# Scores and A times V in 64-row tiles, with the two row halves in two PSUM banks

## The edit

Each matmul of the scores and of A times V is made as two, one for partitions 0 to 63 and one for partitions 64 to 127. Each has 64 moving columns in place of 128, and writes its own PSUM bank: bank index is now the row half, and the columns of a bank run over both quarters of the round. The products that are left out were those with the zero blocks between the two halves. Since a bank now holds parts of both quarters, scores and attention are made for a round at once, with one semaphore increment at the end of it, and the waits follow (`s_ps`, `av_ps` count rounds). The copy into pt writes another order of blocks, and ScalarE's copy of the attention's output (`attention_out`) takes a row half of the round, reads PSUM in order and writes at a stride over heads. GpSimd's spread changes as VectorE's does, and the calls change from two quarters to one round. K's path, the softmax, the projections and all DMAs are the same.

```diff
@@ -122,7 +122,7 @@
         mx = sb("mx", [P, 2, 32])
         inv = sb("inv", [P, 2, 32])
         weights = sb("weights", [P, 2, 2, 512])
-        pt = sb("pt", [P, 2, G, OCT, P])
+        pt = sb("pt", [P, 2, 2 * OCT * G // 2, P])
         ot = sb("ot", [P, 2, H, P])
         oc = sb("oc", [P, G, C, P])
         aff_o = sb("aff_o", [P, SC, F])
@@ -261,7 +261,7 @@
                 if r == 0:
                     sp.wait_ge(s["zeroed"], 1)
                 else:
-                    sp.wait_ge(s["s_ps"], 2 * r)
+                    sp.wait_ge(s["s_ps"], r)
                 for g in range(G):
                     kd_dma(sp, r, g).then_inc(s["kd_landed"], DMA)
@@ -428,19 +428,23 @@
                                                 start=(i == 0 and a == d), stop=(i == C - 1 and a == 1))
                 last.then_inc(s["proj_ps"], 1)
-            def scores(q):
-                k = q % Q
-                pe.wait_ge(s["kd_landed"], (q // 2 + 1) * G * DMA)
-                if q >= 2:
-                    pe.wait_ge(s["shifted"], q - 1)
-                for u in range(OCT):
-                    for pair in range(4):
-                        tok = QT * k + 8 * u + 2 * pair
-                        last = nc.tensor.matmul(
-                            ps_s[32 * pair:32 * pair + 32, q % 2, P * u:P * u + P],
-                            kt[:, tok:tok + 2, :].rearrange("p t h -> p (t h)"),
-                            kd[:, :, PAIRS * (q % 2) + 4 * u + pair, :], start=True, stop=True)
+            def scores(r):
+                pe.wait_ge(s["kd_landed"], (r + 1) * G * DMA)
+                if r > 0:
+                    pe.wait_ge(s["shifted"], 2 * r)
+                for q in (2 * r, 2 * r + 1):
+                    for u in range(OCT):
+                        for pair in range(4):
+                            tok = QT * (q % Q) + 8 * u + 2 * pair
+                            column = 64 * (OCT * (q % 2) + u)
+                            for half in range(2):
+                                rows = slice(64 * half, 64 * half + 64)
+                                last = nc.tensor.matmul(
+                                    ps_s[32 * pair:32 * pair + 32, half, column:column + 64],
+                                    kt[rows, tok:tok + 2, :].rearrange("p t h -> p (t h)"),
+                                    kd[rows, 2 * half:2 * half + 2, PAIRS * (q % 2) + 4 * u + pair, :],
+                                    start=True, stop=True)
                 last.then_inc(s["s_ps"], 1)
             def values(q):
@@ -454,22 +458,27 @@
                                                kt[:, tok:tok + 8, :].rearrange("p t h -> p (t h)"), ident)
                 last.then_inc(s["v_ps"], 1)
-            def attention(q):
-                k = q % Q
-                pe.wait_ge(s["vs_ready"], q + 1)
-                pe.wait_ge(s["pt_act"], q + 1)
-                pe.wait_ge(s["pt_dve"], q + 1)
-                pe.wait_ge(s["pt_pool"], q + 1)
-                if q >= 2:
-                    pe.wait_ge(s["ot_ready"], q - 1)
-                elif q == 0:
+            def attention(r):
+                pe.wait_ge(s["vs_ready"], 2 * r + 2)
+                pe.wait_ge(s["pt_act"], 2 * r + 2)
+                pe.wait_ge(s["pt_dve"], 2 * r + 2)
+                pe.wait_ge(s["pt_pool"], 2 * r + 2)
+                if r > 0:
+                    pe.wait_ge(s["ot_ready"], 2 * r)
+                elif r == 0:
                     pe.wait_ge(s["factors_o"], 3)
-                for u in range(OCT):
-                    for g in range(G):
-                        last = nc.tensor.matmul(ps_a[32 * g:32 * g + 32, q % 2, P * u:P * u + P],
-                                                vs[:, OCT * k + u, 32 * g:32 * g + 32], pt[:, q % 2, g, u, :],
-                                                start=True, stop=True)
+                for q in (2 * r, 2 * r + 1):
+                    for u in range(OCT):
+                        n = OCT * (q % 2) + u
+                        for g in range(G):
+                            for half in range(2):
+                                rows = slice(64 * half, 64 * half + 64)
+                                last = nc.tensor.matmul(
+                                    ps_a[32 * g:32 * g + 32, half, 64 * n:64 * n + 64],
+                                    vs[rows, OCT * (q % Q) + u, 32 * g:32 * g + 32],
+                                    pt[rows, g // 2, 2 * n + g % 2, 64 * half:64 * half + 64],
+                                    start=True, stop=True)
                 last.then_inc(s["av_ps"], 1)
@@ -611,35 +617,36 @@
                 if q == 0:
                     act.wait_ge(s["zeroed"], 2)
                 if q >= 2:
-                    act.wait_ge(s["av_ps"], q - 1)
+                    act.wait_ge(s["av_ps"], q // 2)
                 for pair in range(2):
                     rows = slice(32 * pair, 32 * pair + 32)
                     last = nc.scalar.activation(
-                        pt[rows, q % 2, :, :, 32 * pair:32 * pair + 32].rearrange("p g u f -> p u g f"),
-                        turned[rows, q % 2, :].rearrange("p (u g f) -> p u g f", u=OCT, g=G), ACT.Copy)
+                        pt[rows, q % 2, :, 32 * pair:32 * pair + 32],
+                        turned[rows, q % 2, :].rearrange("p (n f) -> p n f", f=32), ACT.Copy)
                 last.then_inc(s["pt_act"], 1)
             def values_out(q):
                 k = q % Q
                 act.wait_ge(s["v_ps"], q + 1)
                 if q >= Q:
-                    act.wait_ge(s["av_ps"], q - Q + 1)
+                    act.wait_ge(s["av_ps"], q // 2 - 1)
                 nc.scalar.activation(vs[:, OCT * k:OCT * k + OCT, :],
                                      ps_v[:, q % 2, :].rearrange("p (u f) -> p u f", u=OCT),
                                      ACT.Copy).then_inc(s["vs_ready"], 1)
-            def attention_out(q):
-                b, k = divmod(q, Q)
-                act.wait_ge(s["av_ps"], q + 1)
+            def attention_out(r, half):
+                b, k = divmod(2 * r, Q)
+                act.wait_ge(s["av_ps"], r + 1)
                 if k == 0 and b >= 2:
                     act.wait_ge(oc_landed[b - 2], len(OF_SP) * DMA)
                     act.wait_ge(oc_pool[b - 2], len(OF_POOL) * DMA)
                 if b < B - 1:
-                    dst = ot[:, b % 2, :, QT * k:QT * k + QT]
+                    dst = ot[:, b % 2, :, QT * k:QT * k + 2 * QT]
                 else:
-                    dst = ot_last[:, k // 2, :, QT * (k % 2):QT * (k % 2) + QT]
-                nc.scalar.activation(dst,
-                                     ps_a[:, q % 2, :].rearrange("p (t h) -> p h t", h=H),
+                    dst = ot_last[:, k // 2, :, :]
+                nc.scalar.activation(dst.rearrange("p h (n e t) -> p e n t h", e=2, t=4)[:, half, :, :, :],
+                                     ps_a[:, half, :].rearrange("p (n t h) -> p n t h", t=4, h=H),
                                      ACT.Copy).then_inc(s["ot_ready"], 1)
             load_sqrt()
@@ -773,7 +780,7 @@
             def maxima(q):
                 r = q % 2
-                dve.wait_ge(s["s_ps"], q + 1)
+                dve.wait_ge(s["s_ps"], q // 2 + 1)
                 nc.vector.tensor_reduce(mx[:, r, :], by_token(ps_s[:, r, :]), AX_X, ALU.max).then_inc(s["max_ready"], 1)
             def shift(q):
@@ -815,11 +822,11 @@
                 if q == 0:
                     dve.wait_ge(s["zeroed"], 2)
                 if q >= 2:
-                    dve.wait_ge(s["av_ps"], q - 1)
+                    dve.wait_ge(s["av_ps"], q // 2)
                 rows = slice(32 * 2, 32 * 2 + 32)
                 nc.vector.tensor_copy(
-                    pt[rows, q % 2, :, :, 32 * 2:32 * 2 + 32].rearrange("p g u f -> p u g f"),
-                    turned[rows, q % 2, :].rearrange("p (u g f) -> p u g f", u=OCT, g=G)).then_inc(s["pt_dve"], 1)
+                    pt[rows, q % 2, :, 32 * 2:32 * 2 + 32],
+                    turned[rows, q % 2, :].rearrange("p (n f) -> p n f", f=32)).then_inc(s["pt_dve"], 1)
             def finish(p):
...
```

More of the change, by code:

```diff
@@ L504, in _ @@
             for r in range(ROUNDS):
-                scores(2 * r)
-                scores(2 * r + 1)
+                scores(r)
                 values(2 * r)
@@ L510, in _ @@
                 if r > 0:
-                    attention(2 * r - 2)
-                    attention(2 * r - 1)
+                    attention(r - 1)
                 for p in FILLS[r][1:]:
                     projection(p)
-            attention(NQ - 2)
-            attention(NQ - 1)
+            attention(ROUNDS - 1)
             for p in range(AFTER, len(ITEMS)):
@@ L689, in _ @@
                 if r > 0:
-                    attention_out(q0 - 2)
-                    attention_out(q1 - 2)
+                    attention_out(r - 1, 0)
+                    attention_out(r - 1, 1)
                 spread(q0)
@@ L702, in _ @@
```

(12 more changed lines are left out.)

## What the kernel has to compute

```python
def modulated_linear(x, s, aff_w, aff_b, w, b):
    style = s @ aff_w.T + aff_b
    w_mod = w[None, :, :] * style[:, None, :]
    demod = jax.lax.rsqrt(jnp.sum(w_mod * w_mod, axis=2) + EPS)
    w_mod = w_mod * demod[:, :, None]
    return jnp.einsum('bni,boi->bno', x, w_mod) + b
kx = modulated_linear(x, s, k_aff_w, k_aff_b, k_w, k_b)
kx = kx.reshape(B, N, H, D)
q = k = v = kx
scores = jnp.einsum('bnhd,bnjd->bnhj', q, k) / math.sqrt(D)
A = jax.nn.softmax(scores, axis=-1)
out = jnp.einsum('bnhj,bnjd->bnhd', A, v).reshape(B, N, F)
out = modulated_linear(out, s, o_aff_w, o_aff_b, o_w, o_b)
x + out
```

## The kernel as it stood

| | before |
|---|---|
| median of 3 runs | 179.78 us (178.38 to 179.81) |
| the profiled execution's own time | 178.95 us |
| its span, slowest core (core 4) | 177.1 us |
| spans of all cores | 173.8 to 177.1 us |
| granted TensorE clock, mean by core | 0.971 to 0.990 |
| PE busy | 156.6 us (88%), 2082 instructions |
| PE weight loads busy | 127.4 us (72%) |
| VectorE busy | 116.4 us (66%) |
| ScalarE busy | 91.1 us (51%) |
| GpSimd busy | 91.3 us (52%) |
| DMA moved | 26.92 MB, 152 GB/s on average |

### Profiler output for the unedited kernel

How to read it: one execution, slowest core, us unless ns; L and a number is a source line. 1 busy time by engine, 2 the same in 40 slices (tenths; PEclk the granted TensorE clock), 3 DMA queues, 4 the chain that set the end, 5 groups by cost and what they waited for, 6 DMA issues and landing times. The chain is left out here.

```text
span 177.1 us, 5053 instructions; the slowest of 8 cores (173.8 to 177.1 us)
## 1 busy us (share of the span) xinstructions
PE 156.6 (88%) x2082; PEld 127.4 (72%) x2082; DVE 116.4 (66%) x211; ACT 91.1 (51%) x161; POOL 91.3 (52%) x104
## 2 busy tenths in 40 slices
PE   7999769999999996799994789996489998999693
PEld 5888658986888874778773477775267776888692
DVE  1000198992289697995925899977999997417252
ACT  3113836927636947868536628548346579003210
POOL 8268092000004329898298906998807761794000
PEclk9999996999999999999999999999999999999999
DMA  4899993022316974077974089751903650326444
GB/s 130 232 329 327 307 312 117 4 65 61 118 60 181 161 194 106 19 236 154 246 232 89 17 243 226 193 131 36 273 20 107 170 146 0 76 59 189 161 171 177
DMA packets 16486, 26.92 MB, mean 152 GB/s; under 512 B 2608, under 2 KB 6960, under 8 KB 16464
## 3 DMA queue, kind: packets, MB, share of 16 engines
q1 hardware_dynamic: 15504, 25.03, 50.1%
q0 software_dynamic: 960, 1.57, 3.7%
HBM read 10.87 MB, written 7.34 MB: 103 GB/s over the span
## 5 line engine op out<-in xcount | busy, mean ns | idle before, releaser
L427 PE MATMUL ps_p<-split,wo 128*128 128x512 f32 (+1 forms) x168 | 37.6, 372 | 7.1 <-DVE split L722 5.5
L915 POOL TENSOR_TENSOR weights<-ex,inv 128x512 f32<-128x512 f32 x16 | 16.8, 1059 | 42.2 <-DVE inv L801 27.8
L427 PEld LDWEIGHTS ps_p<-split,wo 128*128 128x128 f32 x168 | 27.3, 188 | 15.5 <-issue 6.5
L427 PE MATMUL ps_p<-split,wk 128*128 128x512 f32 x144 | 36.1, 401 | 0.0
L427 PEld LDWEIGHTS ps_p<-split,wk 128*128 128x128 f32 x144 | 26.3, 188 | 7.1 <-ACT ks L587 1.0
L617 ACT ACTIVATE pt<-weights 32x512 f32<-32x512 f32 x32 | 20.2, 631 | 12.8 <-DVE weights L810 12.5
L722 DVE SCALAR_TENSOR_TENSOR split<-oc,style,split 128x512 fp32r<-128x512 f32 (+1 forms) x20 | 16.2, 873 | 10.9 <-ACT split L536 10.9
L606 ACT ACTIVATE ex<-ex 128x512 f32<-128x512 f32 x16 | 10.1, 633 | 22.6 <-DVE ex L784 22.6
L440 PE MATMUL ps_s<-kd,kt 128*32 128x128 f32 x512 | 15.6, 274 | 6.2 <-DMA kd<-kt 6.2
L440 PEld LDWEIGHTS ps_s<-kd,kt 128*32 128x32 f32 x512 | 13.5, 110 | 9.4 <-DMA kd<-kt 7.6
L536 ACT ACTIVATE split<-oc,style 128x512 fp32r<-128x512 f32 (+1 forms) x20 | 11.1, 628 | 14.4 <-DMA oc<-ot 14.3
(11 more groups left out here) (84 smaller groups left out, 230.0 us busy)
## 6 DMA issues: line engine op xcount, KB each, us to landing
kd<-kt SPq DMA_DIRECT2D x32, 128.0 KB, 2.5
out<-xs SPq DMA_DIRECT2D x16, 256.0 KB, 2.5
xs<-in_x SPq DMA_DIRECT2D x3, 1024.0 KB, 16.6
k_scratch<-ks SPq DMA_DIRECT2D x6, 512.0 KB, 3.9
kt_in<-k_scratch SPq DMA_DIRECT2D x12, 256.0 KB, 6.1
oc<-ot SPq DMA_DIRECT2D x30, 64.0 KB, 2.4
oc<-ot POOLq DMA_DIRECT2D x18, 64.0 KB, 2.5
ks<-in_k_w_t SPq DMA_DIRECT2D x4, 256.0 KB, 7.0
```

What stands on the lines that cost most here:

```text
L427: last = nc.tensor.matmul(bank, w[:, a, i, P * c:P * c + P], moving, start=(i == 0 and a == d), stop=(i == C - 1 and a == 1))
L915: nc.gpsimd.tensor_tensor(prob[:, r, :].rearrange("p (n j) -> p n j", j=H), ex[:, r, :].rearrange("p (n j) -> p n j", j=H), inv[:, r, :].u ...
```

## On the chip

Change in run time: +1.6%.

The changed kernel took 182.27 us (median of 4 runs, 181.46 to 182.34) against 179.38 us (median of 4 runs, 178.38 to 179.81): a ratio of 1.0159, 95% interval 1.0103 to 1.0214. It is slower by about 2.9 us, where 179.2 us was predicted and the range ended at 181.6 us.

What follows compares the result with a forecast made beforehand. The prediction put TensorE at only 3% of the chain that ended last, against GpSimd 10%, VectorE 8% and SyncE's DMA queue 7%. Its terms summed to 0 to -1 us, giving 179.2 us, range 177.2 to 181.6.

Steps and rivals of the forecast that it cites:

- little of this reaches the end: TensorE's saving of 4 to 12 us over 16 blocks hardly shortens the kernel, as scores wait for DMAs or VectorE comes late.
- I estimate 1.1 to 1.7 us for a round's block: TensorE's block for a round takes 1.1 to 1.7 us, so 4 to 12 us of its time over the 16 blocks.
- But the instructions double: In scores on TensorE, a round's 64 matmuls, in 1.95 us at about 27 ns apart, become 128.
- issue allows a spacing well under 27 ns: TensorE can issue matmuls closer than 27 ns, since eight weight loads of 32 columns took 0.16 us together.
- the sum is 0 to -1 us: Over the whole kernel, all effects together change the time by 0 to -1 us.
- The copies on the other engines keep their number and size: Copies on engines other than TensorE stay the same in number and size; no time was given for them.
- The single signal at a round's end: At VectorE's wait for scores, one signal where half the work sufficed loses about the faster block's gain, up to 0.5 us.
- The strongest way to slower: 64-row tiles on TensorE don't overlap: blocks take 3.4 us, kernel about 183.5 us; slower by over 1% had chance 0.19.

## Looking back

### Why the prediction was wrong

The main cause of the measured outcome is the number of TensorE's instructions. The change doubles the matmuls of scores and A times V (2082 to 3106 records), and this alone, made in the kernel before with 128-row matmuls and everything else kept, took 182.19 us against 180.64, a ratio of 1.0105 (1.0021 to 1.0189). Half of the changed kernel's matmuls taken away, so that the count is again 2082, brought it to 0.9974 (0.9933 to 1.0014), with the 64-row tiles in place. Neither run moves the count quite alone: the first also lengthens a TensorE block by 0.1 to 0.2 us, and leaving work out shortens the blocks. But shorter blocks can't be what decides, as the changed kernel has shorter ones than before (1.48 us in place of 1.95) and is slower. The count accounts for about 1.05% of the 1.59% that the change cost; the rest stays open, as said below.

How the count reaches the end, as far as the traces show it: the core fetched its instructions in 16 KB DMA packets, 24 in place of 16. After the 48th us, about where the rounds start, the 8 cores together show 104 DMA issues of SyncE over 0.9 us, against 58 before the change (the common issue takes 0.4 to 0.6 us). Of the 104, 94 had a fetch that started during them, within 1 us ahead or 0.5 us behind; of the 784 shorter issues only 163 had one, so the meeting isn't chance. Before, 41 of 58 had one, so there are other long issues too. In the stretch in which SyncE issues the fourth round's kd and the load of batch 2's keys, no fetch was under way on any core before the change and 1.9 in the mean after it. The issues there took 6.83 us in place of 4.91, the last load came in later, and GpSimd, which starts on it 0.45 us after it lands, started 1.1 us later behind its copy of batch 1's keys. From there to the third such copy the pace was as before (25.7 us, 25.8 before), so the delay stayed, and 0.6 us more was lost behind it. That a fetch and a slow issue go together is shown; which of the two hinders the other, and by what path, is not. TensorE also stopped inside its blocks beside fetches, 2.6 us a core in all after the change and never before it. In A times V each such stop of over 1 us was followed by a wait of the next scores for kd, of 1.2 us or more, which it only shortened. In the kernel before with twice the instructions five of nine such stops had no wait behind them, so there a part of the loss may have come that way; this wasn't told apart.

Point by point:

- That "little of this reaches the end", as TensorE is not on the chain: right. TensorE's busy time for them fell from 31.4 to 25.3 us and gave nothing back.
- "I estimate 1.1 to 1.7 us for a round's block": right, 1.48 us, or 11.6 ns a record in place of 30 (block time by records). The sum made of it was a little off: 16 blocks at 1.1 us would have saved 13.6 us and not 12. The 6.1 us lie in both. The Trainium skill, on the page "TensorEngine Tiling (Array Packing)", section "Instruction Overhead", gives each matmul about 60 cycles of overhead, which at 2.4 GHz would be 25 ns, an estimate from that page. On eight tiles this trace shows less than half of it.
- "But the instructions double" was priced by TensorE's issue alone ("issue allows a spacing well under 27 ns"), and this is the step that failed: "the sum is 0 to -1 us" had no term for where the instructions come from. The profile of the kernel before had the row, 16 packets of 16 KB in the instruction queue, and the chain of waits had the engine that suffers, SyncE's queue, at 7%. The Trainium skill, on the page "Runtime: NRT & Kernel Launch", section "Instruction fetch mechanics", says that instructions are refilled in 16 KiB blocks of 256, with which the 16 and 24 packets agree, and that the cost of crossing a block is "mostly hidden". Here it was not hidden: a block of A times V stood 3.43 us in its middle, and SyncE's issues beside a fetch took 0.91 us in the mean and up to 3.0, against 0.55 for the others.
- "The copies on the other engines keep their number and size": their number and size stayed, but the copy of the attention's output, which now walks heads innermost and writes at a stride, went from 600 to 1127 ns, 8.4 us over 16. The prediction had overlooked it. It cost nothing measurable: alone in the kernel before it gave a ratio of 1.0007 (0.9968 to 1.0045). ScalarE was busy for only 55% of the span there.
- "The single signal at a round's end" was to lose about as much as the faster block gains: VectorE's wait for scores rose from 2.6 to 4.0 us over the kernel, but it was 4.0 us too with the old signals and twice the instructions, and with the new signals kept and only A times V back in 128 rows the ratio was 0.9997 (0.9942 to 1.0052). No loss that shows.
- The strongest way to slower was to be that "64-row tiles don't overlap", with blocks of 3.4 us and a time of about 183.5 us. They do overlap (1.48 us), and the loss came from elsewhere; that this time lies nearer to the measured 182.27 us than the forecast is chance.

What stays open: by which path the instructions cost time, beyond the 1.1 us around batch 2's load. The change as a whole gave 1.0159 and the same kernel with the quick copy 1.0104, on another chip. The intervals overlap, and whether the copy adds up to half a per cent on top of the instructions wasn't told apart. Nor is the last microsecond or so on the slowest core, of which 1.4 us came from 24 matmuls at a lower granted clock, tied to the change.

### What to carry to other kernels

When TensorE isn't on the chain, splitting its matmuls to save its time is likely to gain little, and it can hurt: here 2048 more instructions were eight more 16 KB fetches on the DMA engines, one for each 256. Before doubling an engine's instructions, look at the instruction queue's row among the DMA queues, and at whether a queue that issues small DMAs back to back is on the chain; a fetch beside such a stretch made it about 1.0 us longer here, and about half of that reached the next engine. To find it, compare the durations of the same DMA issues before and after, not the engines' busy times.

### What the runs showed of the hardware that was not expected

- A DMA issue on SyncE of 0.43 us took 1.44 us (2.28 us in another run) while an instruction fetch of 16 KB was under way.
- TensorE can stop inside a block: 3.43 us in the changed kernel, 3.17 us with 512 extra records. That it stops for want of instructions is inferred from the times: all 27 stops of over 1 us in the eight traces ended 1.23 to 1.57 us behind the end of an instruction fetch.
- ScalarE's copy of 128x512 from PSUM took 1122 to 1127 ns with the output written at a stride of 512 B from element to element (256 B in the last batch), and 600 ns with runs of 4 or 32 elements written in order and the input read at a stride. The strided side that costs is the output's.
- 64-row by 32-column tiles ran at 11.6 ns a matmul record with 64 moving columns; 128-row by 32-column ones with 64 moving columns at 16.1 (2.06 us for 128), and with 128 columns at 30 (1.95 us for 64).
